# The orders of all engines changed, in the steady state, the first four pairs and the drain of a fused graph kernel

## What was changed

Only the orders in which the engines take their operations change, with the place in the round at which a few of them begin; every operation is still done once for each pair. The steady state's four orders are shown whole, and of the first pairs and the drain TensorE's part in extracts. The other engines' lists of the first pairs and of the drain are changed in the same way and left out here.

```diff
@@ TensorE: the order of one iteration
             def iteration(p):
-                values(p.back(5))
-                scores(p.back(5))
-                sh(p.back(2), 1)
-                sh(p.back(2), 0)
-                out1(p.back(1), 1)
-                out1(p.back(1), 0)
                 out2(p.back(2), 1)
+                attention(p.back(5))
                 out2(p.back(2), 0)
                 node_matrix(p)
-                z_transposed(p.back(4))
-                attention(p.back(5))
+                values(p.back(4))
                 sx(p, 0)
                 sx(p, 1)
+                sh(p.back(1), 1)
+                scores(p.back(4))
+                sh(p.back(1), 0)
+                out1(p, 1)
+                out1(p, 0)
+                z_transposed(p.back(3))
...
@@ ScalarE: the order of one iteration
             def iteration(p):
+                relu(p.back(2), 0)
+                copy_zT(p.back(5))
+                first_row_rounded(p)
+                copy_s_rest(p.back(1))
+                normalise_h(p.back(2), 1)
+                normalise_h(p.back(2), 0)
+                split_sx(p.back(1))
+                split_sh(p.back(2), 1)
+                split_x1T(p.back(4))
+                edge_degree_rounded(p)
+                split_sh(p.back(2), 0)
                 exponential(p.back(5))
                 normalise_x1(p.back(3))
-                edge_degree_rounded(p)
-                split_sh(p.back(2), 0)
-                split_x1T(p.back(4))
+                normalise_y(p.back(6))
+                relu(p.back(1), 1)
                 copy_values(p.back(5))
-                first_row_rounded(p)
-                relu(p.back(1), 1)
-                relu(p.back(1), 0)
-                copy_s_rest(p)
-                copy_zT(p.back(4))
-                normalise_h(p.back(1), 1)
-                split_sx(p)
-                normalise_h(p.back(1), 0)
-                normalise_y(p.back(6))
-                split_sh(p.back(1), 1)
...
@@ VectorE: the order of one iteration
             def iteration(p):
+                add_s(p.back(1), 1)
+                moments_can_start(p.back(3), ln2)
+                statistics(p.back(6), ln3, 1)
+                statistics(p.back(6), ln3, 0)
+                moments(p.back(3), ln2)
+                moments_can_start(p.back(6), ln3)
                 incidence(p)
                 node_weights(p.back(1))
-                attention(p.back(6))
-                statistics(p.back(6), ln3, 0)
-                statistics(p.back(6), ln3, 1)
+                moments(p.back(6), ln3)
                 score_bias(p.back(5))
-                moments_can_start(p.back(6), ln3)
                 split_sx(p.back(1))
                 split_sh(p.back(2), 1)
-                moments(p.back(6), ln3)
+                split_x1T(p.back(4))
+                first_conv(p.back(1), 1)
                 transpose_blocks(p.back(3))
-                first_conv(p.back(1), 1)
+                first_conv(p.back(1), 0)
                 split_sh(p.back(2), 0)
-                split_x1T(p.back(4))
                 statistics(p.back(1), ln1, 1)
-                first_conv(p.back(1), 0)
+                statistics(p.back(1), ln1, 0)
                 second_conv(p.back(2), 1)
+                moments_can_start(p.back(1), ln1)
                 statistics(p.back(2), ln2, 1)
-                statistics(p.back(1), ln1, 0)
-                moments_can_start(p.back(1), ln1)
-                add_s(p, 1)
-                add_s(p, 0)
                 moments(p.back(1), ln1)
+                attention(p.back(5))
                 second_conv(p.back(2), 0)
                 statistics(p.back(2), ln2, 0)
-                moments_can_start(p.back(2), ln2)
+                add_s(p, 0)
                 shift_h(p.back(1))
-                moments(p.back(2), ln2)
...
@@ GpSimd: the order of one iteration
             def iteration(p):
+                beta_term_scaled(p.back(2))
+                first_row_rest(p)
+                rstd_of_y(p.back(6))
                 edge_degree_rest(p)
+                beta_term_biased(p.back(2))
+                weigh(p.back(5))
+                degree_term(p.back(1))
                 residual(p.back(2))
-                first_row_rest(p)
-                degree_term(p.back(1))
                 edge_weights(p)
-                weigh(p.back(5))
                 add_value_bias(p.back(3))
                 rstd_of_h(p.back(1))
-                rstd_of_y(p.back(6))
                 rstd_of_x1(p.back(2))
-                beta_term_scaled(p.back(1))
-                beta_term_biased(p.back(1))
...
@@ TensorE: the first pairs
             pe.wait_ge(w1T_lo_ready, DC)
-            out1(pair(0), 0)
             out1(pair(0), 1)
             node_matrix(pair(1))
-            beta_w2()
+            out1(pair(0), 0)
             sx(pair(1), 0)
             sx(pair(1), 1)
+            beta_w2()
+            node_matrix(pair(2))
+            out1(pair(1), 1)
             out1(pair(1), 0)
-            out1(pair(1), 1)
-            node_matrix(pair(2))
             pe.wait_ge(mT_hi_ready, 2 * DC)
...
+            sh(pair(2), 1)
+            sh(pair(2), 0)
+            out1(pair(3), 1)
+            out1(pair(3), 0)
+            z_transposed(pair(0))
             over_pairs(pe, iteration, start=4, end=PAIRS)
...
@@ TensorE: the drain
             k = PAIRS - 1
-            values(pair(PAIRS - 5))
-            sh(pair(PAIRS - 2), 1)
-            scores(pair(PAIRS - 5))
-            out1(pair(k), 1)
-            sh(pair(k - 1), 0)
-            out1(pair(k), 0)
-            z_transposed(pair(PAIRS - 4))
             values(pair(k - 3))
+            out2(pair(k - 1), 0)
             out2(pair(k - 1), 1)
             scores(pair(k - 3))
             attention(pair(PAIRS - 5))
-            out2(pair(k - 1), 0)
+            sh(pair(k), 0)
             sh(pair(k), 1)
-            sh(pair(k), 0)
-            attention(pair(k - 3))
             values(pair(k - 2))
             out2(pair(k), 0)
...
```

More of the change, by code:

```diff
@@ L608, in _ @@
             sx(pair(2), 0)
+            out2(pair(0), 0)
             sx(pair(2), 1)
-            out2(pair(0), 0)
             sh(pair(1), 1)
@@ L640, in _ @@
             x1_transposed(pair(k - 1))
+            attention(pair(k - 3))
+            z_transposed(pair(k - 2))
             out2(pair(k), 1)
-            z_transposed(pair(k - 2))
+            scores(pair(k - 2))
             z_transposed(pair(k - 1))
-            scores(pair(k - 2))
             values(pair(k - 1))
             x1_transposed(pair(k))
+            attention(pair(k - 2))
             scores(pair(k - 1))
-            attention(pair(k - 2))
+            last_values(pair(k), 0)
             z_transposed(pair(k))
             attention(pair(k - 1))
-            last_values(pair(k), 0)
             last_scores(pair(k), 0)
@@ L838, in iteration @@
-                normalise_h(p.back(1), 0)
-                normalise_y(p.back(6))
-                split_sh(p.back(1), 1)
             first_row_rounded(pair(0))
             edge_degree_rounded(pair(0))
+            split_w1T()
             copy_s_rest(pair(0))
-            split_w1T()
+            first_row_rounded(pair(1))
             split_sx(pair(0))
-            first_row_rounded(pair(1))
             edge_degree_rounded(pair(1))
+            copy_s_rest(pair(1))
+            first_row_rounded(pair(2))
@@ L850, in _ @@
+            relu(pair(0), 1)
             split_w2g()
-            copy_s_rest(pair(1))
-            relu(pair(0), 1)
             relu(pair(0), 0)
-            first_row_rounded(pair(2))
-            split_mT()
             edge_degree_rounded(pair(2))
             split_sx(pair(1))
+            copy_s_rest(pair(2))
+            split_mT()
+            normalise_h(pair(0), 1)
+            edge_degree_rounded(pair(3))
             normalise_h(pair(0), 0)
-            normalise_h(pair(0), 1)
-            first_row_rounded(pair(3))
@@ L861, in _ @@
-            copy_s_rest(pair(2))
-            relu(pair(1), 0)
             relu(pair(1), 1)
             split_sh(pair(0), 1)
-            edge_degree_rounded(pair(3))
+            relu(pair(1), 0)
             split_wvT()
             split_sh(pair(0), 0)
-            split_sx(pair(2))
+            first_row_rounded(pair(3))
             normalise_h(pair(1), 1)
             normalise_h(pair(1), 0)
+            split_sx(pair(2))
             split_sh(pair(1), 1)
@@ L874, in _ @@
             relu(pair(2), 1)
[L875 to L880, removed]
             over_pairs(act, iteration, start=4, end=PAIRS)
             k = PAIRS - 1
-            split_x1T(pair(k - 3))
+            relu(pair(PAIRS - 2), 0)
+            copy_zT(pair(PAIRS - 5))
+            copy_s_rest(pair(PAIRS - 1))
+            normalise_h(pair(PAIRS - 2), 1)
+            normalise_h(pair(PAIRS - 2), 0)
+            split_sx(pair(PAIRS - 1))
+            copy_values(pair(PAIRS - 5))
+            split_sh(pair(PAIRS - 2), 1)
             normalise_x1(pair(k - 2))
```

(187 more changed lines are left out.)

## The program it belongs to

```python
# x [64,128,256], adj [64,128,128]
H  = (adj != 0);  w = adj's first row
Dn = 1/(H @ w);   Be = 1/(sum of H over nodes)
conv(x, W, b) = Dn * (H @ (Be * (H.T @ (x @ W.T)))) + b
h  = layer_norm(relu(conv(x, W1, b1)), gamma, beta)     # 512 wide
x1 = layernorm(x + conv(h, W2, b2) + x)                 # 256 wide
q, k, v = x1 @ Wq.T + bq, x1 @ Wk.T + bk, x1 @ Wv.T + bv
p  = adj * exp(q @ k.T);  p = p / sum of p over keys
out = layernorm(x1 + p @ v)
```

## Baseline

| what | before |
|---|---|
| median of 3 runs | 467.46 us (466.9 to 468.12) |
| profiled execution: its own time, its span | 468.19 us, 465.3 us |
| TensorE products (PE) | busy 444.5 us, 96% |
| VectorE (DVE) | busy 389.4 us, 84% |
| GpSimd (POOL) | busy 344.9 us, 74% |
| ScalarE (ACT) | busy 305.2 us, 66% |
| chain that ended last | PE 74%, DVE 11%, issue 8%, ACT 3% |

### One profiled run, no edit

The page is one execution under the profiler, slowest core; times in us unless marked ns, Lnnn a source line. Parts: engine busy times, 40 slices in busy tenths (PEclk is TensorE's granted clock), DMA queues, the critical chain, the costliest instruction groups (busy, mean ns, idle before and its releaser), DMA issues.

```text
span 465.3 us, 12446 instructions
## 1 busy us (share of the span) xinstructions
PE 444.5 (96%) x3194; PEld 414.1 (89%) x3194; DVE 389.4 (84%) x1297; ACT 305.2 (66%) x717; POOL 344.9 (74%) x621
## 2 busy tenths in 40 slices
PE   8888999999999999999999999999999999999994
PEld 7688999989889899989999889998999999999983
DVE  4789788898888888889888889889888888988855
ACT  3556656657766667775767776666776666777673
POOL 3457778778778678777777868877877877788654
PEclk9899999999999999999999999999999999999998
DMA  8304221333222333321333222233222233222102
GB/s 249 114 1 120 63 92 59 114 115 101 95 78 74 109 113 103 100 79 57 112 113 113 94 75 82 87 113 113 95 97 86 77 98 115 104 85 76 59 35 90
DMA packets 41793, 43.66 MB, mean 94 GB/s; under 512 B 4896, under 2 KB 28960, under 8 KB 41760
## 3 DMA queue, kind: packets, MB, share of 16 engines
q1 hardware_dynamic: 41472, 43.28, 28.9%
q10 hardware_dynamic: 288, 0.00, 0.0%
HBM read 27.01 MB, written 16.25 MB: 93 GB/s over the span
## 4 chain that ended last, share of the span: by engine, by line
PE 74%; DVE 11%; issue 8%; ACT 3%; POOL 1%; DVEq 1%; ACTq 0%; POOLq 0%
PE bank L376 16%; PE bank L377 15%; PE bank L378 15%; PE bank L453 10%; PE bank L430 6%; PE bank L523 5%; PE bank L534 5%; DVE h_pre L1049 2%; PE bank L422 2%; DVE ln_stats L1018 2%; DVE sh_lo L1064 1%; ACT x L796 1%; DVE x_blocks L1082 1%; PE bank L383 1%; DVE y_pre L1118 1%
## 5 line engine op out<-in xcount | busy, mean ns | idle before, releaser
L721 ACT ACTIVATE h_relu<-h_pre 128x512 f32<-128x512 f32 x64 | 40.3, 633 | 58.5 <-DVE h_pre L1049 57.9
L376 PE MATMUL bank<-w2g_hi,sh_hi 128*128 128x256 f32 x256 | 72.4, 283 | 1.1 <-DVE sh_lo L1064 1.1
L377 PE MATMUL bank<-w2g_lo,sh_hi 128*128 128x256 f32 x256 | 71.9, 281 | 0.0
L378 PE MATMUL bank<-w2g_hi,sh_lo 128*128 128x256 f32 x256 | 71.8, 280 | 0.0
L1386 POOL TENSOR_TENSOR ln_rstd<-ln_ve,neg_half 128x2 f32<-128x2 f32 x95 | 66.0, 695 | 7.4
L728 ACT ACTIVATE h_norm<-h_relu,ln_shift,ln_rstd 128x512 f32<-128x512 f32 x64 | 51.5, 809 | 20.4 <-DVE ln_shift L1057 20.4
L453 PE MATMUL bank<-s_mat,h_norm 128*128 128x128 f32 x512 | 63.1, 276 | 0.2 <-ACT h_norm L728 0.2
L453 PEld LDWEIGHTS bank<-s_mat,h_norm 128*128 128x128 f32 x512 | 60.1, 192 | 0.5 <-ACT h_norm L728 0.4
L376 PE MATMUL bank<-w1T_hi,sx_hi 128*128 128x512 f32 x128 | 53.8, 421 | 6.5 <-issue 4.4
L735 ACT ACTIVATE sh_hi<-bank 128x512 fp32r<-128x512 f32 x64 | 38.0, 595 | 20.4 <-PE bank L453 20.3
L377 PE MATMUL bank<-w1T_lo,sx_hi 128*128 128x512 f32 x128 | 51.1, 400 | 0.0
(11 more groups left out here) (125 smaller groups left out, 1354.7 us busy)
## 6 DMA issues: line engine op xcount, KB each, us to landing
x_in<-in_x_dram SPq DMA_DIRECT2D x32, 256.0 KB, 2.7
out_dram<-y SPq DMA_DIRECT2D x31, 256.0 KB, 2.1
x_dram<-x_blocks SPq DMA_DIRECT2D x30, 256.0 KB, 2.0
x1T<-x_dram SPq DMA_DIRECT2D x120, 64.0 KB, 2.0
adj_in<-in_adj_dram SPq DMA_DIRECT2D x32, 128.0 KB, 2.2
adjT<-in_adj_dram SPq DMA_DIRECT2D x32, 128.0 KB, 2.5
w1T<-in_L_gnn_W_dram SPq DMA_DIRECT2D x2, 256.0 KB, 3.7
w2T<-in_L_gnn_W_dram SPq DMA_DIRECT2D x1, 512.0 KB, 6.6
```

The costliest lines, as they stand in the source:

```text
L376: pe.matmul(psum, hi, r_hi, start=start, stop=False)
L377: pe.matmul(psum, hi, r_lo, start=False, stop=False)
L378: return pe.matmul(psum, lo, r_hi, start=False, stop=stop)
L721: act.activation(h_relu[:, g, :], h_pre[:, g, :], ACT.Relu).then_inc(relu_done[g], 1)
```

## A guess before measuring

The prediction took TensorE to bound the kernel. It summed 2.5 us in the steady state and about 1.3 us at the ends to 3.8: 467.5 - 3.8 = 463.7 us, range 457 to 470.

## Timing with the edit

New time over old: 0.9751, so faster.

The kernel after takes 455.23 us (median of 4 runs, 454.69 to 457.26), the kernel before 467.18 us in the same comparison: a ratio of 0.9751, with an interval of 0.9715 to 0.9787. That is 12 us faster, three times the forecast 3.8 us.

What follows compares the result with a forecast made beforehand.

Steps and rivals of the forecast that it cites:

- TensorE bounds, so no order can give more than its idle time.: Inner stretches: TensorE busy 58.50 and 59.55 of 60 us, leaving at most 1.50 us, or 0.45 in the best stretch.
- The 6.3 us: Steady state, 60 to 420 us: six times 1.05 us if every stretch matched the best; two fifths, 2.5 us, booked.
- VectorE isn't the bound, so this gives back slack and no time by itself.: VectorE's SBUF operations moved from under GpSimd's long ones: x1T_lo 859 ns against sh_lo's 683, 0.18 us a pair, only slack.
- sh_hi and sh_lo get 1.4 us more before out2.: TensorE's round turned about half a pair: sh_hi and sh_lo of a pair get some 1.4 us more before out2 reads.
- The tight cover of the node matrices.: Only values' products cover them, slack near zero; if sx waits for graph 0's add_s, 0.2 us in 28 pairs, 473 us.
- The ends.: Idle of 4.96 us in the first 30 and 7.79 in the last 16; about 1.3 of 12.7 us gained.

## Review

### Why the direction was right and the size wrong

**The main cause.** In the kernel before, TensorE waited in nearly every round for results that stood too late in VectorE's queue, and the change gave VectorE an order in which they are ready when TensorE needs them. The two results are sx_lo (the low part of sx, read by out1) and u (which frees the PSUM bank of the next node matrix). VectorE waited 26.8 us in 360 for ScalarE's x1 and GpSimd's rstd, and handed both over late; after the change it waits 1.0 us for x1 and 24.3 us for TensorE, and a round takes 13.39 us instead of 13.71, 8.6 us over 27 rounds. Two runs show it. With 0.47 us a round of VectorE's statistics left out of the kernel before, and no order changed, it took 459.96 us against 466.89. With VectorE's attention and its statistics alone put back ahead of sx_lo in the kernel after, it took 482.17 us against 455.23.

**"TensorE bounds, so no order can give more than its idle time."** This is the step that failed. The forecast took TensorE's busy time (58.50 us of 60) as the measure of what was left and allowed 6.3 us at most in the steady state, of which it booked 2.5; the rounds gave 8.6. Busy time of pipelined products overstates: with modelled ends, a short wait between two products is hidden under the end of the first. The same 3194 products show 444.5 us of busy time before and 438.8 after, and only some 1.6 us of that is clock. The distance between the starts of one operation in successive rounds does not overstate. It was 13.71 us, where the undisturbed rounds after take 13.14 to 13.18, so some 0.55 us a round, or 15 us, was there to be had. The trace of the kernel before shows most of this by itself: its best regular rounds take 13.25 to 13.33 us. The 6.3 us were also misread by the forecast's own rule. They give all six stretches the 1.5 us of idle of one of them, while TensorE's row for all of them is, before:

```profile
60.00:420.00 360.00, 352.89 (x2567) 330.38 (x2567) 313.20 (x1046) 242.75 (x573) 281.15 (x493) 1.00 0.29 94
```

That is 7.1 us of idle; brought to the level of the best stretch (0.45 us in 60), it would give 4.4 us, half of what the rounds gave.

**"VectorE isn't the bound, so this gives back slack and no time by itself."** Wrong for the same kernel. VectorE was busy 52.65 us of 60, but nearly all of the rest was waits for ScalarE and GpSimd and the gaps between its operations. Never between 60 and 420 us did it wait over 0.15 us for TensorE, while TensorE waited for it: that is the sign that VectorE's queue, with what it waits for, was the bound. The size of the term was right (x1T_lo, the low part of x1 transposed, took 859 ns before, 681 after), its worth was not: with VectorE's x1T_lo and one of its sh_lo exchanged, and nothing else, the kernel before took 464.67 us, 2.2 us less. In a round where VectorE has even less slack the same exchange is worth far more: with attention moved behind sx_lo the kernel before took 483.3 us, and with the exchange on top 465.82 us.

**"sh_hi and sh_lo get 1.4 us more before out2."** In the kernel before, that room was not what was short: the wait stood in front of out1. There the new round of TensorE leaves less (2.7 us between sx and out1 instead of 4.1), and it pays only because VectorE now starts sx_lo 1.3 us after sx_hi in most rounds instead of 2.9 or more. The forecast didn't look at this pair of operations, though the trace of the kernel before has it. The room counts once sx_lo is early. With attention behind sx_lo and the exchange of x1T_lo and sh_lo, but TensorE's round left as it was, nothing waited in front of out1 any more; instead out2 took 3.24 us a round and not 2.84, since sh_lo wasn't there, and the kernel took 465.82 us.

**The tight cover of the node matrices.** The fear was that sx would wait for the sum of S, 0.2 us a round, and lead to 473 us. TensorE's loads waited for that sum 0.8 us in four rounds, together, between 60 and 420 us. By the distance of starts it is somewhat more: the eight products of sx take 0.78 us in 17 of the 27 rounds and 0.88 to 1.10 in the other ten (0.78 in all rounds before), 1.8 us in all. The sum that was late was graph 1's, behind an idle stretch of VectorE (see below), and not graph 0's behind second_conv, which the forecast named. The slack was thin and nearly enough.

**The ends.** Forecast 1.3 us, found about 3 by work done, of which some 1.6 us is the higher clock that the profiled run after had in the first 21 us. Which of the moves in the first pairs and the drain brought the rest wasn't tried apart.

**What stays open.** How the gain divides between VectorE's order and TensorE's isn't one number: VectorE's attention put back alone costs more than the whole gain, and the same attention moved alone in the kernel before costs 16 us. They fit each other, and a part of such an order can't be priced alone. VectorE's whole new order with TensorE's old round wasn't tried, and the two of its moves that were tried there together gained about 1 us: that VectorE's results came late is shown, how much of the 12 us would be left without TensorE's new round is not. A wait of about 0.55 us in front of out1 remains in nearly every fourth round. The loop's body holds four rounds. After, VectorE shows 1.9 us of idle with no releaser in five gaps, four rounds apart, in front of s_mat, the first operation of its new list; before, it was 2.1 us in five gaps, four rounds apart, in front of hT, the first of its old list. That the turn of the loop makes them, and through them the waits left in front of out1, is argued from this and wasn't tried.

### What to carry to other kernels

Don't ask only which engine has the highest busy share, but whether it waits for another one that never waits for it. Here TensorE, busy 98% between 60 and 420 us, waited for VectorE, busy 87%, and VectorE waited for ScalarE and GpSimd only; the bound was VectorE's queue with those waits in it. The sign holds for one order: with attention put back in the kernel after, TensorE and VectorE waited for each other. Measure a pipelined kernel's round by the distance between starts of the same operation, and compare the rounds with each other; the best ones show what is within reach. An operation moved in such a queue moves everything behind it, so look first at which later operation will now be late, and at what it will meet on the other engines.

### What the runs showed of the hardware

- VectorE's subtraction with both inputs in SBUF (x1T_lo) and GpSimd's operations (hb, pT and ln_rstd among them) exclude each other, and the one that comes second is held until the first has ended. The kernel before, in one of six such rounds:

```profile
265.48 1.04 POOL L1377 TENSOR_TENSOR hb<-hT,be_parts 128x512 fp32r<-128x512 f32 x1
265.58 1.49 DVE L1096 TENSOR_TENSOR x1T_lo<-x1T,x1T_hi 128x512 fp32r<-128x512 f32 x1
266.48 1.19 POOL L1462 TENSOR_TENSOR pT<-adjT,e_mat 128x256 f32<-128x256 f32 x1
```

  x1T_lo came 0.10 us behind hb and ended 0.55 us after it, and pT, due at 266.48, ended 0.60 us after x1T_lo. Alone the subtraction takes 0.68 us and pT 0.74; the 27 x1T_lo of the kernel before are 21 at 0.68 and six at 1.49 to 1.58, with nothing between. The subtraction of the same size with one input in PSUM (sh_lo) stayed at 674 to 693 ns in all 54 executions of the 27 rounds before, whatever GpSimd did. The Trainium skill says this in "SBUF — State Buffer", section "Who interferes with whom": an instruction of VectorE with two SBUF inputs contends with one of GpSimd that reads SBUF, and the one that comes second waits for the whole of the first. The trace agrees.
- The change did not end the meetings, it chose who loses. Before, GpSimd's hb lost (1.52 us instead of 1.04 in most rounds); after, hb takes 1.04 and the short ones lose, ln_rstd 803 ns on average instead of 695. In 27 rounds hb and pT lose 12.4 us before, ln_rstd and ln_ve 14.3 after (each operation less the shortest of its kind). GpSimd loses no less than before; what counts is whether the loser is VectorE with no slack.
- Such a queue amplifies a small difference. With attention moved behind sx_lo in the kernel before, one sh_lo of 0.7 us ahead of x1T_lo or behind it decided whether x1T_lo starts after hb or before it, and with that over 17.5 us (483.3 against 465.82), 0.64 us in each of 27 rounds.
